# A recurrent layer on eight cores: a pair's four state matmuls move from behind the odd tile's mix to ahead of its carry

**Profile.** One profiled execution on the slowest core, in us unless ns is written; L12 is line 12 of the kernel. 1 busy time (PEld: TensorE's weight loads), 2 busy tenths in 40 slices (PEclk: granted clock), 3 DMA queues, 4 the chain that ended last, 5 costly groups with the idle time before them and its releaser, 6 DMA issues.

```text
span 542.4 us, 10725 instructions; the slowest of 8 cores (539.9 to 542.4 us)
## 1 busy us (share of the span) xinstructions
PE 501.0 (92%) x2738; PEld 232.3 (43%) x2792; DVE 376.9 (69%) x755; ACT 383.9 (71%) x769; POOL 173.0 (32%) x167
## 2 busy tenths in 40 slices
PE   0598799999999999999999999999999999799995
PEld 0244444444444444444444444444444443234442
DVE  3848567757788686868686878778786547645544
ACT  2342644577888888888888888888887787869521
POOL 7110002141324141433333333334243233535322
PEclk9999999999999999999999999999999999979998
DMA  8999929724546365565544554645233333363332
GB/s 230 160 257 202 189 63 257 165 79 100 138 136 168 123 166 147 155 157 137 174 120 156 144 167 98 177 110 192 67 125 111 103 118 117 118 193 116 142 133 77
DMA packets 25571, 78.50 MB, mean 145 GB/s; under 512 B 7076, under 2 KB 7204, under 8 KB 24744
## 3 DMA queue, kind: packets, MB, share of 16 engines
q1 hardware_dynamic: 22344, 63.13, 40.1%
q0 software_dynamic: 3168, 14.68, 13.6%
HBM read 70.33 MB, written 16.91 MB: 161 GB/s over the span
## 4 chain that ended last, share of the span: by engine, by line
PE 77%; DVE 7%; ACT 7%; issue 7%; DMA 1%; DVEq 0%; another core or an unknown queue 0%; ACTq 0%
PE bank L370 27%; PE bank L485 19%; PE bank L502 18%; PE bank L534 3%; ACT pzb L740 2%; PE bank L507 2%; PE bank L362 2%; PE bank L462 2%; PE bank L522 1%; DMA xb<-x 1%; DVE st L817 1%; DVE st L818 1%; PE bank L442 1%; PE bank L544 1%; ACT al_sb L673 1%
## 5 line engine op out<-in xcount | busy, mean ns | idle before, releaser
L302 POOL TENSOR_TENSOR area<-area 128x1024 f32<-128x1024 f32 x31 | 73.1, 2359 | 259.8 <-DVE area L904 259.8
L502 PE MATMUL bank<-wb_h,xnt_h 128*128 128x512 bf16 x503 | 119.4, 379 | 0.7
L485 PE MATMUL bank<-wvo_h,xnt_h 128*128 128x512 bf16 x500 | 117.2, 385 | 1.2 <-ACT al_sb L673 0.4
L740 ACT ACTIVATE pzb<-pzb,bkc 128x128 f32<-128x128 f32 x256 | 109.8, 516 | 0.0
L485 PEld LDWEIGHTS bank<-wvo_h,xnt_h 128*128 128x128 bf16 x512 | 50.2, 99 | 58.4 <-issue 6.4
L502 PEld LDWEIGHTS bank<-wb_h,xnt_h 128*128 128x128 bf16 x512 | 48.4, 98 | 55.3
L327 POOL TENSOR_SCALAR_AFFINE_SELECT pzb<-pzb 128x1024 f32<-128x1024 f32 x32 | 63.6, 1988 | 18.7 <-DMA pzb<-pzs 18.7
L1030 DVE TENSOR_TENSOR area<-bank,bbc 128x512 f32<-128x512 f32 x64 | 43.7, 687 | 33.3 <-PE bank L507 30.1
L370 PE MATMUL bank<-wq_h,xnt_h 128*128 128x512 bf16 x250 | 61.3, 388 | 0.6 <-issue 0.2
L370 PE MATMUL bank<-wk_h,xnt_h 128*128 128x512 bf16 x249 | 59.0, 379 | 2.1 <-DVE q_sb L839 1.1
L370 PE MATMUL bank<-wal_h,xnt_h 128*128 128x512 bf16 x248 | 59.4, 379 | 0.5 <-issue 0.3
(11 more groups left out here) (123 smaller groups left out, 650.5 us busy)
## 6 DMA issues: line engine op xcount, KB each, us to landing
pzb<-pzs SPq DMA_DIRECT2D x32, 512.0 KB, 5.8
area<-x SPq DMA_DIRECT2D x32, 512.0 KB, 3.3
out<-area SPq DMA_DIRECT2D x31, 512.0 KB, 6.1
xb<-x SPq DMA_DIRECT2D x22, 512.0 KB, 5.6
xb<-x POOLq DMA_DIRECT2D x4, 512.0 KB, 25.4
wv_h<-wv POOLq DMA_DIRECT2D x2, 1024.0 KB, 24.1
wo_h<-wo POOLq DMA_DIRECT2D x2, 1024.0 KB, 30.6
wb_h<-wb POOLq DMA_DIRECT2D x2, 1024.0 KB, 14.1
```

The lines of the kernel that those rows point to most:

```text
L302: e.tensor_tensor(xr(j), xr(j), tb(j), op=ALU.add).then_inc(s_o, 1)
L485: ins = e.matmul(bank[4 + hf][:], xnt(j, kk), wvo_h[:, co:co + 512], start=(kk == 0), stop=(kk == KCH - 1))
L502: e.matmul(bank[6 + hf][:], xnt(j, kk), wb_h[:, co:co + 512], start=(kk == 0), stop=False)
L740: e.activation(out=t[:, :, h:h + 1], in_=t[:, :, h:h + 1], func=AF.Exp, bias=bkc[:, b + h:b + h + 1]).then_inc(s_wex, 1)
```

**Starting point.**

| what | value |
| --- | --- |
| median time | 544.02 us |
| lowest time | 543.83 us |
| span of the profiled execution (slowest core, 4) | 542.4 us |
| spans of the 8 cores | 539.9 to 542.4 us |
| busy TensorE matmul | 501.0 us, 92% of the span, 2738 records |
| busy VectorE / ScalarE / GpSimd | 69% / 71% / 32% |
| chain that ended last | TensorE 77%, VectorE 7%, ScalarE 7%, issue 7%, DMA 1% |
| mean granted TensorE clock, core 4 | 0.990 |

**Computes.**

```python
def step(carry, inp):                    # over the 2048 tokens
    ln, nm, sg = carry
    a_t, b_t, vl_t, vs_t = inp           # decay and gain per head; log and sign of v
    ln = _stable_lse(a_t + ln, b_t)
    dec = a_t[..., None] + nm            # the old state, decayed
    new = b_t[..., None] + vl_t[:, None, :]
    m = jnp.maximum(dec, new)
    ssum = sg * jnp.exp(dec - m) + vs_t[:, None, :] * jnp.exp(new - m)
    ...
    y = (nsg * jnp.exp(nm - ln[..., None])).sum(-2)
    return ((ln, nm, nsg), y)
...
s = _L0_attn_ref(xn, W_q, W_k, W_v, W_alpha_w, W_alpha_b, W_o)   # the recurrence, then @ W_o.T
g = _silu(_L0_ffn_ref(xn, base_w, base_b, lora_A, lora_B, router_w, router_b))
x = x + s * g
```

**Change tried.** The four state matmuls of a pair are issued directly ahead of `mix` of the odd tile, so that TensorE does base, state, carry, bias, mix in place of base, carry, bias, mix, state. Since the state reads both tiles' u, it now waits for the casts of u itself. Nothing is computed otherwise.

```diff
             def state(p):
 
+                e.wait_ge(s_ulo, 2 * p + 2)
+                e.wait_ge(s_uhi, 2 * p + 2)
                 e.wait_ge(s_eer, 2 * p + 2)
                 for hf in range(2):
                     for s in range(2):
@@ -631,9 +633,9 @@
                 if i >= NS:
                     chains(c)
                 if j >= 0:
-                    mix(j)
                     if j % 2 == 1 and j // 2 < NP - 1:
                         state(j // 2)
+                    mix(j)
```

**Effect.** The kernel needs nearly the same time, 0.24% less.

| | before | after |
| --- | --- | --- |
| median time | 543.83 us | 542.50 us |
| lowest time | 542.37 us | 541.64 us |
| span of the profiled execution, slowest core | 542.4 us | 540.8 us |
| time of that execution | not known | 542.39 us |

The kernel before was measured again beside the changed one, 19 times each, so its median differs a little from the one given above. The ratio is 0.9976 with a 95% interval of 0.9967 to 0.9985: the kernel is faster by about 1.3 us (0.8 to 1.8), well within 2%.

What follows compares the result with a forecast made beforehand. TensorE's program order was taken to bound the kernel; three changes of shape in place of four cut the stretch from 1.50 to 1.41 us, 0.1 us per pair, 1.5 us over 15 pairs: likeliest 542.6 us, within 541.3 to 544.3.

Steps and rivals of the forecast that it cites:

- program order on TensorE bounds the place: End of a steady odd tile: TensorE, busy 92% of the span, runs in order without idle time, so start-to-start time counts.
- The price of a change of tiling: Odd tile's end: full to 32-column state costs 0.10 us over full to full, the 8-row carry about as much.
- going from the state to the carry, from 32 columns to 8 rows, is one change and not two: Odd tile's end: state to carry was assumed to cost what one change costs, making the stretch 1.41 us.
- strongest way to a slower kernel: State to carry dearer by 0.2 us than assumed: 0.1 us lost per pair, 545.5 us; slower by over 2% given 0.02.
- the state's new waits for the casts of u: Ahead of the odd tile's state: cost nothing, as the upper half's cast ends at 323.24, 3 us ahead.
- the later mix: Odd tile's mix ends about 0.3 us later; no cost, as VectorE's gate takes it up after the next tile's statistics.
- The count: Pairs that gain: 15 pairs with a state, 0.1 us less each, 1.5 us in all, all on the path.
- What an earlier state does for VectorE: VectorE's state update behind the earlier state matmuls: the prediction gave no gain for it.

**Why the prediction was right.**

The kernel got 1.3 us faster (543.83 to 542.50 us, ratio 0.9976, interval 0.9967 to 0.9985), and the main cause is that TensorE changes its tiling three times at the end of an odd tile in place of four, at 0.106 us for each change saved. A tiling is the part of the array that a matmul's weights take. The end of an odd tile has two groups that take a part of it: the carry (8 rows of weights) and the state (32 columns). Around them stand full 128x128 weights: the last base matmul (L507), the two matmuls of the mix (L534) and the next tile's q (L370). Before, the order was base, carry, mix, state, q; now it is base, state, carry, mix, q. The prediction said 542.6 us for this reason.

**That program order on TensorE bounds the place: right.** The prediction took the start-to-start time on TensorE alone as what counts. TensorE is busy 93% of the span after, and at the end of a steady odd tile its rows follow each other without idle time.

**The price of a change of tiling: right.** The prediction read from the rows of before that going from full to 32-column or 8-row weights, or back, costs about 0.10 us beyond a full matmul's 0.22, and forecast 1.41 us from the last base matmul to the next q in place of 1.50. The changed kernel shows 1.40. From tile to tile it is 0.106 us per pair (231.89 to 231.04 us over eight pairs). Three other kernels show that in these pairs it is the number of changes and not the place of the state. With the state between the halves of base, earlier still but with four changes, the eight pairs take 231.90 us. With the state between carry and mix, later but with three changes, they take 231.04 us. With the state's four matmuls doubled in place the pairs take 0.217 us more each, so a second group without a change costs only what a full matmul costs. The prediction spoke of four changes per pair; these are the ones at the odd tile's end, and the even tile's carry makes two more (0.31 us in and 0.32 out at the median, in both kernels), which the change leaves alone.

The weight loads show where the steps differ. This is their timeline at the end of an odd tile, first before the change, then after (start us, us, line, and in brackets the load path's idle time ahead of it):

```profile
325.86 0.10 PEld L507 LDWEIGHTS bank<-lb_h,gr_h 128*128 128x128 bf16 x1
326.38 0.09 PEld L522 LDWEIGHTS bank<-nch,cwr 8*128 8x128 bf16 x2 [0.42 <-issue]
...
326.71 0.11 PEld L534 LDWEIGHTS bank<-area,wst_h 128*128 128x128 bf16 x2 [0.23 <-issue]
327.25 0.10 PEld L544 LDWEIGHTS bank<-area,eer 128*32 128x32 bf16 x4 [0.42 <-issue]
327.58 0.55 PEld L370 LDWEIGHTS bank<-wq_h,xnt_h 128*128 128x128 bf16 x4 [0.23 <-issue]
```

```profile
326.33 0.10 PEld L507 LDWEIGHTS bank<-lb_h,gr_h 128*128 128x128 bf16 x1
326.86 0.10 PEld L546 LDWEIGHTS bank<-area,eer 128*32 128x32 bf16 x4 [0.42 <-issue]
327.19 0.09 PEld L522 LDWEIGHTS bank<-nch,cwr 8*128 8x128 bf16 x2 [0.23 <-issue]
...
327.51 0.11 PEld L534 LDWEIGHTS bank<-area,wst_h 128*128 128x128 bf16 x2 [0.23 <-issue]
327.74 0.53 PEld L370 LDWEIGHTS bank<-wq_h,xnt_h 128*128 128x128 bf16 x3
```

In the first fence the load of the last base matmul (L507) starts at 325.86 and its matmul at 326.08: within one tiling the load runs 0.2 us ahead, beneath the matmul before. Each load that has idle time in brackets belongs to a change of tiling: it starts within 0.01 us of its own matmul (327.25 for the state, 327.58 for q), and nothing runs ahead. Four such idle gaps stand in the first fence, three in the second; the one ahead of q is gone. The Trainium skill's page "TensorEngine Tiling (Array Packing)", section Key Properties, states that changing the tiling mode, and not just the tile, drains TensorE. The traces agree that each change costs and put the price here at 0.106 us, less than a whole matmul's record of 0.38 us; that the array drains they do not show.

**That going from the state to the carry, from 32 columns to 8 rows, is one change and not two: right, and it was the open point.** The prediction assumed that this step costs what one change costs, and named a dearer step, 0.2 us over that, as its strongest way to a slower kernel. The step takes 0.33 us, as much as from the state to a full matmul.

**That the state's new waits for the casts of u, and the later mix, cost nothing: right in the steady pairs.** The cast of u is done 3.1 us ahead of the state, and VectorE takes up the mix 3.3 us after its end.

**The count was off by one.** The prediction took 15 pairs at 0.1 us, 1.5 us; its own sum, 1.50 to 1.41, is 0.09 and would have given 1.35. The first pair has no carry, so there the state stands between two full matmuls in either order and two changes stay two: from tile 0 to tile 2 it is 29.56 us before and after. So it is 14 pairs times 0.106 us, 1.48 us. That the sum comes out the same is because the price was taken too low by about as much, which is luck.

**What an earlier state does for VectorE was put at nothing, and at one place it is worth about 0.25 us.** From tile 22 to tile 24 the kernel gained 0.40 us (19.77 to 19.37), where the saved change explains 0.106. Before, VectorE's update of the state waited for the state's matmuls in three late pairs, the first of them the pair of tiles 20 and 21; after, in none. These are that update and the second mix matmul of tile 22, which waits for VectorE's cast of u, on core 0, first before, then after:

```profile
442.91 0.75 DVE L933 SCALAR_TENSOR_TENSOR ncsf<-ncsf,epr,bank 128x512 f32<-128x512 f32 x1 [0.27 <-PE bank L544]
451.19 0.67 DVE L954 CAST area<-bank 128x512 bf16<-128x512 f32 x1
452.00 0.38 PE L534 MATMUL bank<-area,wst_h 128*128 128x512 bf16 x1 [1.03 <-DVE area L954]
```

```profile
441.99 0.74 DVE L935 SCALAR_TENSOR_TENSOR ncsf<-ncsf,epr,bank 128x512 f32<-128x512 f32 x1
450.26 0.67 DVE L956 CAST area<-bank 128x512 bf16<-128x512 f32 x1
451.08 0.38 PE L534 MATMUL bank<-area,wst_h 128*128 128x512 bf16 x1 [0.78 <-DVE area L956]
```

From update to cast it is 8.3 us in both, so the cast comes earlier by what the update no longer waits, and TensorE's wait for it falls from 1.03 to 0.78 us, 0.25 of the 0.29 us that were left to explain. On all 8 cores the weight loads of tile 22's two mix matmuls come 1.14 to 1.16 us apart, where they were 1.39 or 1.40. With the state between carry and mix the update doesn't wait either, and tiles 22 to 24 take 19.37 us too. In the steady pairs the update never waited for the state, so there was nothing to gain there.

**What isn't accounted for.** From the first mix to the last the median core gained 1.64 us, less than the 1.78 us that 14 saved changes and those 0.29 us add up to; the difference lies between tiles 24 and 26, where the cores spread too far to read it. Ahead of the first mix the cores differ more than the whole gain (135.0 to 138.2 us before, 135.4 to 139.2 after), so that the measured time came within 0.1 us of the forecast is luck too; that it is faster, by 0.8 to 1.8 us, is not.

**What to carry to other kernels.**

Here matmuls that use a part of the array's rows or columns cost a change of tiling on the way in and on the way out, 0.1 us each beside 0.22 us for a full 512-column matmul. Where TensorE's program order bounds a step, try such groups next to each other: for this kernel's 8-row group and its 32-column group the order among them doesn't matter, only the number of changes. In the trace the changes are found as weight loads that start together with their matmul in place of one matmul ahead. Count them, multiply by the difference between the step there and a full step, and the gain of an order can be estimated before it is built. Then look at each engine that the moved group releases, and at what waits for that engine, in every part of the run and not in the steady part alone.

**What the runs showed of the hardware.**

- A step from 32-column to 8-row matmuls, or the other way (0.33 and 0.32 us), takes no longer than a step from either to full matmuls (0.33 and 0.32 us).
- The first weight load of a new tiling never started ahead of its matmul in these rows by more than 0.01 us, whereas with the state's four matmuls issued twice in a row all four loads of the second group ran 0.2 us ahead. The weight-load timeline of that kernel on its slowest core shows the eight loads in one row of 0.12 us, at the start of the first group:

```profile
328.97 0.12 PEld L546 LDWEIGHTS bank<-area,eer 128*32 128x32 bf16 x8 [0.42 <-issue]
329.52 0.09 PEld L522 LDWEIGHTS bank<-nch,cwr 8*128 8x128 bf16 x2 [0.42 <-issue]
```

- The Trainium skill's page "TensorE: Matmul & The Clock Gate", section "What happens when you issue a matmul", states that the queue pulls weight loads ahead of running matmuls when the row groups don't conflict or when they go to the background weight buffer. The rows within one tiling agree (0.2 us ahead); at a change of tiling they show none pulled ahead.
- A 32-column load takes 0.092 us at the median and a full one 0.098 us, so an exposed load alone has about the size of the price, 0.106 us. Whether the price is the load or an emptying of the array that holds the load back, no run told apart.
